# The end of the last batch in a macaron transformer kernel: an addition moved ahead on VectorE, a bias moved from GpSimd to VectorE, and fewer dummy transposes on TensorE

## Chip, cores and metric

One Trainium2 chip, all eight of its cores. Each core computes four of the 32 batches by itself; no data passes between cores. The metric is the device time of the slowest core, in microseconds, lower is better.

## What is computed

The input is x, (32, 256, 128) in fp32. The reference, cut to what matters:

```python
x = x + 0.5 * ffn0(layernorm(x))        # token-mixing FFN, sigmoid gate
x = x + attn0(layernorm(x))             # one head of size 128
x = x + 0.5 * ffn0(layernorm(x))
x = x + 0.5 * ternary(layernorm(x))     # w_ternary * alpha, plus bias
x = x + attn1(layernorm(x))             # 16 heads of size 64
x = x + 0.5 * ternary(layernorm(x))     # the last layer
```

For the last layer the kernel does not normalise x first. The ternary weight is centred in the setup, so that the mean falls out, and the layer is x + bias/2 + rstd * (x W'), with rstd the reciprocal deviation of each token. So the product needs x transposed, and rstd can be computed beside it.

## The kernel before

A core holds its four batches of x in SBUF as [128 tokens, batch, 2 halves, 128]. The first five layers (each batch is a chain of steps over five engines) fill about the first quarter of the span. Then comes attn1 as a pipeline over 32 pairs of heads (`Pair(n)`, batch `n // 8`, pair `n % 8` of the batch): keys and queries are projected and split into high and low parts, moved by DMA into `qk_parts`, row maxima are taken, scores, exp, and `weigh` multiplies the probabilities with the values. Each pair has an even and an odd head, whose results stand in banks 6 and 7, with the denominator as a 129th column.

The results reach x in two ways. VectorE's `divide(t, par)` takes the reciprocal of the denominators (L1392) and, for every even head and for the last odd head of a batch, adds head times reciprocal onto x, one half of the tokens at a time (L1398). The other seven odd heads of a batch are divided by ScalarE into `o_odd` (L1351) and summed by GpSimd into `odd_sum` (L1461), which starts from the output bias. VectorE adds `odd_sum` onto x once per batch (L1387), ahead of the reciprocal of the last odd head.

After a batch's last pair its ternary layer runs: `finish` on VectorE takes statistics and moments (L1405, L454), TensorE transposes x (L1293, "tern turn"), ScalarE copies the result to `xT` (L1344), TensorE projects (L1298, "tern project"), GpSimd adds the bias (`add_bias`, L471) and then computes the deviation (`ln_deviation`: L459 adds epsilon, L461 raises to the power -1/2), and VectorE applies `tern_update` (L706), after which SyncE stores the batch (L1502). For batches 0 to 2 this lies beside the pairs of the next batch. For batch 3 nothing lies beside it. Ahead of its transposes TensorE runs KEEP_WARM dummy transposes of the identity (L1290).

The order of each engine's work is made at build time by a planner: every step has a cost (`part_us`), the steps it needs (`part_ready`), and each engine's list is written out from the best of four passes. Semaphore counts say who waits for whom: `x_added` counts additions onto x, `added(n)` is its value after pair n. GpSimd's last steps stand in the order bias, deviation.

Of the kernel before, what the change touches and what calls it, by code (L numbers as in the profile page):

```python
# [20 lines left out]
ALU = mybir.AluOpType  # L21
# [4 lines left out]
BATCH, S, C = 32, 256, 128  # L26
# [10 lines left out]
ATTN0_SCALE = float(1.0 / np.sqrt(8.0).astype(np.float32))  # L37
ATTN1_SCALE = float(1.0 / np.sqrt(D))
EPS = 1e-5
WARM_UP, KEEP_WARM = 16, 25  # L40

# [45 lines left out]
def macaron_kernel(nc, x_in, w_qkv0, w_proj0, b_proj0, W_r, W_k, W_v, mu_r, mu_k,  # L89
                   W_qkv1, b_qkv1, W_out1, b_out1, w_tern, alpha, bias_tern, pos_t, x_out):  # L90
    ctx = ExitStack()
    with ctx:
# [602 lines left out]
        def turn_x(pe, s, out):  # L695
# [2 lines left out]
                mm = pe.transpose(out[:, j, :], x[:, s, j, :], ident[:, :])  # L698
            return mm

        def tern_update(dve, q, s, y):
            dve.wait_ge(q["y_ready"], s + 1)
            dve.wait_ge(q["rstd"], s + 1)
            dve.wait_ge(q["bias_added"], s + 1)
            for j in range(J):
                dve.scalar_tensor_tensor(out=x[:, s, j, :], in0=y[:, j, :], scalar=rstd[:, s, j:j + 1],  # L706
                                         in1=x[:, s, j, :], op0=ALU.mult, op1=ALU.add).then_inc(q["updated"], 1)
# [104 lines left out]
        def on_dve(t, par):  # L812
            return par == 0 or t.pr == PAIRS - 1

        def added(n):

            return J * (n + 1) + (J + 1) * ((n + 1) // PAIRS)
# [41 lines left out]
        def has_part(engine, name, t):  # L859
            if name in ("misc 0", "misc 1"):  # L860
                use = misc_use(t, int(name[-1]))
                if engine == "dve":
                    return bool(use) and use[0] == "tern project"
                return bool(use) and (engine == "pe" or use[0] != "tern project")
            if name in ("finish", "deviation", "bias"):
                return t.pr == FINISH_AT and 0 <= t.b - 1 < NB
            if name == "store":
                return bool(misc_use(t, 0)) and misc_use(t, 0)[0] == "tern project"
            if name in ("divide odd", "add odd"):
                return t.exists and not on_dve(t, 1)  # L870
            return t.exists
# [2 lines left out]

        def part_us(engine, name, t):
            if name == "odd" and on_dve(t, 1):
                return PART_US["dve", "even"] + 0.44
            if name[:4] != "misc":
                return PART_US[engine, name.split()[0]]
            if engine == "pe":  # L880
                return MISC_US[misc_use(t, int(name[-1]))[0]]
            return PART_US["act", "misc"] if engine == "act" else PART_US["dve", "tern"]
# [11 lines left out]
        def misc_done(engine, use):  # L894
            noted.append(((engine, *use), HOPS[engine]))
            return misc_end.get((engine, *use), NEVER) + HOPS[engine]
# [11 lines left out]
        def b_at(b):  # L908
            return (b + 1) * PAIRS + FINISH_AT

        def misc_ready(engine, t, place):
            what, part, b = misc_use(t, place)
            if engine == "act" and what == "values" and b > 0:
                return max(misc_done("pe", (what, part, b)), done("pe", "weigh odd", (b - 1) * PAIRS + (part // J + 1) * PG - 1))
            if engine == "dve":
                return max(misc_done("pe", (what, part, b)), done("pool", "bias", b_at(b)), done("pool", "deviation", b_at(b)))
            if engine != "pe":
                return misc_done("pe", (what, part, b))
            free_at = misc_freed(t, place)
            if what == "values":  # L920
                return max(free_at, layer_end(b, END) + HOPS["dve"])
            if what == "tern turn":
                return max(free_at, done("dve", "odd", (b + 1) * PAIRS - 1))
            return max(free_at, misc_done("act", ("tern turn", 0, b)))

        def part_ready(engine, name, t):
# [54 lines left out]
            if name == "weigh odd":  # L981
                free_at = odd_done(n - 1) if apart(t) else done("dve", "even", n)
                if n == APART_FROM:
                    free_at = max(free_at, *(layer_end(s, END) + HOPS["dve"] for s in range(NB)))
                return max(done("act", "exp 1", n), free_at)
            if name == "even":
                return done("pe", "weigh even", n)
            if name == "odd" and on_dve(t, 1):
                return max(done("pe", "weigh odd", n), done("pool", "add odd", n - 1))
            if name == "odd":  # L990
                return done("pe", "weigh odd", n)
# [183 lines left out]
        def wait_o_read(eng, t, par):  # L1175

            if par == 0 or t.pr == PAIRS - 1:
                wait(eng, q["x_added"], (added(t.n) if par else added(t.n - 1) + J) if t.n >= 0 else 0)
            else:
                wait(eng, q["odd_divided"], J * (t.n - t.b) + J if t.n >= 0 else 0)  # L1180

# [198 lines left out]
        def attn1_dve(eng):  # L1380
            def divide(t, par):

                start = added(t.n - 1) + J * par
                if par and on_dve(t, par):
                    eng.wait_ge(q["odd_added"], (PAIRS - 1) * (t.b + 1))
                    eng.wait_ge(q["x_added"], start)
                    eng.tensor_tensor(x[:, t.b], x[:, t.b], odd_sum[:, t.b % 2], ALU.add).then_inc(q["x_added"], 1)  # L1387
                    start += 1
                eng.wait_ge(q["pv_ready"], 2 * t.n + par + 1)
                if par:  # L1390
                    wait(eng, q["odd_divided"], J * (t.n - t.b - 1))
                eng.reciprocal(rden1[:, t.slot, par, :], o_head(t, par)[:, :, C]).then_inc(q["rden_ready"], 1)  # L1392
                if not on_dve(t, par):
                    return
                eng.wait_ge(q["rden_ready"], 2 * t.n + par + 1)
                wait(eng, q["x_added"], start)
                for j in range(J):
                    eng.scalar_tensor_tensor(out=x[:, t.b, j, :], in0=o_head(t, par)[:, j, 0:C],  # L1398
                                             scalar=rden1[:, t.slot, par, j:j + 1], in1=x[:, t.b, j, :],
                                             op0=ALU.mult, op1=ALU.add).then_inc(q["x_added"], 1)  # L1400

            def finish(b):
                for j in range(J):
                    eng.wait_ge(q["x_added"], added((b + 1) * PAIRS - 1) - (J - 1 - j))
                    eng.bn_stats(stats[:, b, j, :], x[:, b, j, :]).then_inc(t_f["stats"], 1)  # L1405
                ln_moments(eng, t_f, b)

            def reduce(t, par):
                eng.wait_ge(q["max_scored"], 2 * t.n + par + 1)
                wait(eng, q["mT_ready"], t.n - 1)  # L1410
                eng.tensor_reduce(nm1[:, t.slot, :, M_ROW[par]], halves(MAX_BANK, S), AX_X, ALU.max,  # L1411
                                  negate=True).then_inc(q["max_ready"], 1)

            def part(name, t):
                if name in ("maxima 0", "maxima 1"):
                    reduce(t, int(name[-1]))
                elif name == "rest of queries":
                    eng.wait_ge(q["q_hi_ready"], t.n + 1)
                    eng.scalar_tensor_tensor(out=q_lo[:, t.at], in0=banks[Q_BANK][:, 0:S],
                                             scalar=bqk[:, 0, t.pr:t.pr + 1], in1=q_hi[:, t.at].bitcast(F32),  # L1420
                                             op0=ALU.add, op1=ALU.subtract).then_inc(q["q_lo_ready"], 1)
                elif name == "misc 0":
                    tern_update(eng, t_f, t.b - 1, halves(MISC))
                elif name == "sums":
                    if t.n == 0:
                        eng.wait_ge(u["bqk_ready"], 1)
                        eng.wait_ge(u["attn1_b_loaded"], 16 * 4)
                    eng.wait_ge(q["k_ready"], t.n + 1)
                    wait(eng, q["k_lo_ready"], t.n - 1)
                    wait(eng, q["k_hi_ready"], t.n - 1)  # L1430
                    eng.scalar_tensor_tensor(out=k_sum[:, t.slot, :], in0=banks[K_BANK][:, 0:S],
                                             scalar=bqk[:, 1, t.pr:t.pr + 1], in1=pos[:, :], op0=ALU.add,
                                             op1=ALU.add).then_inc(q["k_sum_ready"], 1)
                elif name in ("even", "odd"):
                    divide(t, int(name == "odd"))
                elif name == "finish":
                    finish(t.b - 1)
            return part
# [130 lines left out]
```

## Time and profile before

| | us |
|---|---|
| median of 3 runs | 244.14 |
| lowest and highest run | 243.40, 244.46 |
| profiled execution: span of its slowest core (core 1) | 241.7 |
| its fastest cores' span (cores 2 and 4) | 238.5 |
| TensorE busy in that span | 224.7 (93%) |
| VectorE busy | 154.4 (64%) |
| ScalarE busy | 148.9 (62%) |
| GpSimd busy | 81.4 (34%) |

For the profiled execution the page gives the span from the first to the last instruction and no kernel time of its own. The median of the runs is 2.44 us above that span, which is taken as what lies around it. PE is TensorE, DVE is VectorE, ACT is ScalarE, POOL is GpSimd, SP is SyncE. In a timeline a row may merge several instructions of the same kind ("x2"), with the time from the first one's start to the last one's end; the last matmul's end is modelled.

### The profile page before, as it was taken

The numbers are of one execution on the slowest core, as the hardware profiler recorded it, in microseconds if no ns is written. First come the engines' busy times: TensorE is split into PE (matmuls) and PEld (weight loads), VectorE is DVE, ScalarE is ACT, GpSimd is POOL, SyncE is SP. The second block draws the span as 40 slices with busy tenths as digits, with TensorE's granted clock in tenths as the row PEclk, the third lists the DMA queues.
The fourth block names the chain that finished last, engine by engine and source line by source line (L and its number), as shares of the span: only waits on it lengthen the run. The fifth ranks groups of instructions, "written<-read, shape, count | busy, mean of one in ns | idle before, by whom it ended". The sixth has DMA issues, their size and how long they took to land.

```text
span 241.7 us, 6725 instructions; the slowest of 8 cores (238.5 to 241.7 us)
## 1 busy us (share of the span) xinstructions
PE 224.7 (93%) x1653; PEld 207.3 (86%) x1653; DVE 154.4 (64%) x478; ACT 148.9 (62%) x376; POOL 81.4 (34%) x136
## 2 busy tenths in 40 slices
PE   6779998999999999999989999999999999999892
PEld 5659976877889989999979999999999999999781
DVE  4555785667877677577784755687566666665541
ACT  4315675554657777777746767666776776766420
POOL 4552362123535234253342213315233223521212
PEclk9988999999999999999999999999999999999999
DMA  4793000000599586555975464683875668655000
GB/s 119 84 246 130 4 1 0 4 0 0 127 227 215 135 214 138 132 133 130 213 182 130 113 174 106 161 194 87 193 188 150 149 170 205 158 131 133 0 1 23
DMA packets 18573, 29.61 MB, mean 123 GB/s; under 512 B 2510, under 2 KB 14312, under 8 KB 18408
## 3 DMA queue, kind: packets, MB, share of 16 engines
q1 hardware_dynamic: 18388, 29.12, 50.5%
q8 instruction: 15, 0.25, 0.4%
q14 instruction: 22, 0.18, 0.2%
q10 hardware_dynamic: 148, 0.07, 0.1%
HBM read 3.49 MB, written 0.52 MB: 17 GB/s over the span
## 4 chain that ended last, share of the span: by engine, by line
PE 82%; issue 5%; ACT 4%; DMA 3%; DVE 3%; SPq 1%; POOL 1%; DVEq 0%; ACTq 0%; POOLq 0%
PE bank L1257 24%; PE bank L1211 7%; PE bank L1235 7%; PE bank L1236 6%; PE bank L1283 3%; PE bank L1284 3%; PE bank L1193 3%; PE bank L1285 3%; PE bank L1194 3%; PE bank L1195 3%; DMA w_raw<-in_L_ffn_W_v 2%; PE bank L520 2%; PE bank L614 2%; DMA qk_parts<-halves_of 2%; PE bank L478 2%
## 5 line engine op out<-in xcount | busy, mean ns | idle before, releaser
L1257 PE MATMUL bank<-v,w_raw 128*128 128x129 f32 x512 | 68.5, 278 | 1.8 <-ACT w_raw L1331 0.6
L1411 DVE TENSOR_REDUCE nm<-bank 128x2 fp32r<-128x512 f32 x64 | 44.1, 690 | 33.5 <-PE bank L1211 33.0
L1257 PEld LDWEIGHTS bank<-v,w_raw 128*128 128x128 f32 x512 | 62.1, 191 | 3.8 <-issue 3.1
L1331 ACT ACTIVATE w_raw<-bank 128x512 f32<-128x512 f32 x64 | 37.7, 596 | 9.6 <-PE bank L1236 9.6
L1461 POOL TENSOR_TENSOR odd_sum<-o_odd,odd_sum 128x256 f32<-128x256 f32 x24 | 17.4, 727 | 55.6 <-ACT o_odd L1351 55.6
L1443 POOL TENSOR_TENSOR halves_of<-k_sum,halves_of 128x256 fp32r<-128x256 f32 x32 | 23.5, 734 | 36.8 <-ACT halves_of L1370 36.5
L1235 PE MATMUL bank<-qk_parts 128*128 128x256 f32 x128 | 34.6, 294 | 0.8 <-ACT qk_parts L1359 0.8
L1236 PE MATMUL bank<-qk_parts 128*128 128x256 f32 x128 | 33.0, 281 | 0.0
L1359 ACT CAST qk_parts<-bank 1x256 fp32r<-1x256 f32 x64 | 23.2, 362 | 13.2 <-PE bank L1220 12.2
L1211 PE MATMUL bank<-qk_parts 128*128 128x256 f32 x128 | 27.7, 298 | 1.5 <-ACT qk_parts L1359 1.1
L1398 DVE SCALAR_TENSOR_TENSOR x<-bank,rden,x 128x128 f32<-128x128 f32 x72 | 22.0, 347 | 6.2 <-DVE rden L1392 6.0
L1235 PEld LDWEIGHTS bank<-qk_parts 128*128 128x128 f32 x128 | 24.2, 189 | 1.2 <-issue 0.9
L1376 ACT ACTIVATE halves_of<-bank,bqkv 128x256 fp32r<-128x256 f32 x32 | 15.2, 474 | 15.8 <-PE bank L1195 15.6
L1211 PEld LDWEIGHTS bank<-qk_parts 128*128 128x128 f32 x128 | 19.7, 189 | 5.8 <-issue 5.1
L1236 PEld LDWEIGHTS bank<-qk_parts 128*128 128x128 f32 x128 | 24.3, 190 | 0.1
L1340 ACT COPY v<-bank 128x512 f32<-128x512 f32 x32 | 18.6, 582 | 6.0 <-PE bank L1285 5.8
L1193 PE MATMUL bank<-x_hi,wqk_hi 128*128 128x256 f32 x64 | 20.3, 318 | 0.4 <-DVE x_lo L775 0.4
L1392 DVE RECIPROCAL rden<-bank 128x2 f32<-128x2 f32 x64 | 10.7, 167 | 12.9 <-PE bank L1257 11.0
L1351 ACT ACTIVATE o_odd<-bank,rden 128x128 f32<-128x128 f32 x56 | 17.1, 355 | 2.8 <-DVE rden L1392 2.8
L461 POOL TENSOR_TENSOR rstd<-var_eps,minus_half 128x2 f32<-128x2 f32 x24 | 17.4, 726 | 3.9 <-POOL var_eps L459 0.4
L1194 PE MATMUL bank<-x_lo,wqk_hi 128*128 128x256 f32 x64 | 18.0, 282 | 0.0
L1195 PE MATMUL bank<-x_hi,wqk_lo 128*128 128x256 f32 x64 | 18.0, 281 | 0.0
(144 smaller groups left out, 425.8 us busy)
## 6 DMA issues: line engine op xcount, KB each, us to landing
qk_parts<-halves_of SPq DMA_DIRECT2D x64, 256.0 KB, 3.8
qk_parts<-halves_of SPq DMA_DIRECT2D x64, 128.0 KB, 2.5
w_raw<-in_L_attn_W_qkv SPq DMA_DIRECT2D x1, 1536.0 KB, 15.9
wout<-in_L_attn_W_out SPq DMA_DIRECT2D x1, 512.0 KB
out<-x SPq DMA_DIRECT2D x4, 128.0 KB, 3.3
x<-in_x SPq DMA_DIRECT2D x1, 384.0 KB, 5.5
w_raw<-in_L_attn_w_qkv SPq DMA_DIRECT2D x1, 192.0 KB, 4.3
x<-in_x SPq DMA_DIRECT2D x1, 128.0 KB, 2.2
```

The lines of the kernel that those rows point to most:

```text
L1193: eng.matmul(out, wqk_hi[:, z, cols], x_hi[:, t.b, :], start=True, stop=False)
L1194: eng.matmul(out, wqk_hi[:, z, cols], x_lo[:, t.b, :], start=False, stop=False)
L1195: eng.matmul(out, wqk_lo[:, z, cols], x_hi[:, t.b, :], start=False, stop=True).then_inc(q["k_ready"] if z else q["q_ready"], 1)
L1211: mm = eng.matmul(halves(MAX_BANK, S)[:, j, :], q_twice[:, par, t.at, j * P:(j + 1) * P], k_parts[:, par, t.at, :], start=True, stop=True)
L1235: eng.matmul(out, k_parts[:, par, t.at, keys], q_twice[:, par, t.at, :], start=True, stop=False)
L1236: mm = eng.matmul(out, k_ones[:, par, t.at, keys], q_rest[:, par, t.at, :], start=False, stop=True)
L1257: mm = eng.matmul(o_head(t, par)[:, j, :], p1[:, t.slot, par, c, j * P:(j + 1) * P], v1[:, c, 2 * t.pr + par, :], start=(c == 0), stop=(c ...
L1331: eng.activation(p1[:, t.slot, par, :, :], halves(S_BANK[par], S), ACT.Exp, scale=ATTN1_SCALE).then_inc(q["exp_ready"], 1)
L1359: eng.copy(q_rest[row:row + 1, par, t.at, :], banks[MAX_BANK][row:row + 1, 0:S]).then_inc(q["mT_copied"], 1)
L1398: eng.scalar_tensor_tensor(out=x[:, t.b, j, :], in0=o_head(t, par)[:, j, 0:C], scalar=rden1[:, t.slot, par, j:j + 1], in1=x[:, t.b, j, :], ...
L1411: eng.tensor_reduce(nm1[:, t.slot, :, M_ROW[par]], halves(MAX_BANK, S), AX_X, ALU.max, negate=True).then_inc(q["max_ready"], 1)
L1443: eng.tensor_tensor(k_lo[:, t.at], k_sum[:, t.slot, :], k_hi[:, t.at].bitcast(F32), ALU.subtract).then_inc(q["k_lo_ready"], 1)
```

## The change

For the last batch alone (pair 31, `sum_first`), VectorE adds `odd_sum` onto x ahead of the last even head, and no longer between the last even and the last odd head; the planner's costs and needs follow. For the last batch the bias is added by VectorE, behind the moments, and GpSimd's step "bias" is left out there. KEEP_WARM is 8, not 25.

```diff
-WARM_UP, KEEP_WARM = 16, 25
+WARM_UP, KEEP_WARM = 16, 8
...
+        def tern_bias_dve(dve, q, s):
+
+            dve.wait_ge(q["t_ready"], s + 1)
+            dve.wait_ge(q["moments"], J * (s + 1))
+            dve.tensor_tensor(x[:, s], x[:, s], btern_b[:, :].unsqueeze(1).to_broadcast([P, J, C]),
+                              ALU.add).then_inc(q["bias_added"], 1)
...
+        def sum_first(t):
+
+            return t.n == NB * PAIRS - 1
...
-                return t.pr == FINISH_AT and 0 <= t.b - 1 < NB
+                return t.pr == FINISH_AT and 0 <= t.b - 1 < (NB - 1 if name == "bias" else NB)
...
         def wait_o_read(eng, t, par):
 
             if par == 0 or t.pr == PAIRS - 1:
-                wait(eng, q["x_added"], (added(t.n) if par else added(t.n - 1) + J) if t.n >= 0 else 0)
+                summed = J + int(sum_first(t))
+                wait(eng, q["x_added"], (added(t.n) if par else added(t.n - 1) + summed) if t.n >= 0 else 0)
...
                 start = added(t.n - 1) + J * par
-                if par and on_dve(t, par):
+                if on_dve(t, 1) and par == int(not sum_first(t)):
                     eng.wait_ge(q["odd_added"], (PAIRS - 1) * (t.b + 1))
                     eng.wait_ge(q["x_added"], start)
                     eng.tensor_tensor(x[:, t.b], x[:, t.b], odd_sum[:, t.b % 2], ALU.add).then_inc(q["x_added"], 1)
+                if on_dve(t, 1) and (par or sum_first(t)):
                     start += 1
...
                 elif name == "misc 0":
+                    if t.b == NB:
+                        tern_bias_dve(eng, t_f, t.b - 1)
                     tern_update(eng, t_f, t.b - 1, halves(MISC))
```

How it moves instructions: the orders of ScalarE and SyncE stay, and so do those of the other three up to the end of the last batch. VectorE's end was this (RECIPROCAL of bank6 is the last even head, pair 31; that of bank7 on the first row is the odd head of pair 30, the later one the odd head of pair 31):

```order
L1392 RECIPROCAL rden1<-bank7 128x2 [waits b_pv_ready,b_odd_divided]
L1392 RECIPROCAL rden1<-bank6 128x2 [waits b_pv_ready]
L1398 SCALAR_TENSOR_TENSOR x<-bank6,rden1,x 128x128 [waits b_rden_ready,b_x_added]
L1398 SCALAR_TENSOR_TENSOR x<-bank6,rden1,x 128x128
L1387 TENSOR_TENSOR x<-x,odd_sum 128x256 [waits b_odd_added,b_x_added]
L1392 RECIPROCAL rden1<-bank7 128x2 [waits b_pv_ready,b_odd_divided]
L1398 SCALAR_TENSOR_TENSOR x<-bank7,rden1,x 128x128 [waits b_rden_ready,b_x_added]
L1398 SCALAR_TENSOR_TENSOR x<-bank7,rden1,x 128x128
L1405 BN_STATS stats<-x 128x6 [waits b_x_added] x2
L454 BN_AGGR moments<-stats 128x2 [waits tf_stats] x2
L706 SCALAR_TENSOR_TENSOR x<-bank3,rstd,x 128x128 [waits tf_y_ready,tf_rstd,tf_bias_added]
```

With the change:

```order
L1410 RECIPROCAL rden1<-bank7 128x2 [waits b_pv_ready,b_odd_divided]
L1404 TENSOR_TENSOR x<-x,odd_sum 128x256 [waits b_odd_added,b_x_added]
L1410 RECIPROCAL rden1<-bank6 128x2 [waits b_pv_ready]
L1416 SCALAR_TENSOR_TENSOR x<-bank6,rden1,x 128x128 [waits b_rden_ready,b_x_added]
L1416 SCALAR_TENSOR_TENSOR x<-bank6,rden1,x 128x128
L1410 RECIPROCAL rden1<-bank7 128x2 [waits b_pv_ready,b_odd_divided]
L1416 SCALAR_TENSOR_TENSOR x<-bank7,rden1,x 128x128 [waits b_rden_ready,b_x_added]
L1416 SCALAR_TENSOR_TENSOR x<-bank7,rden1,x 128x128
L1423 BN_STATS stats<-x 128x6 [waits b_x_added] x2
L454 BN_AGGR moments<-stats 128x2 [waits tf_stats] x2
L705 TENSOR_TENSOR x<-x,btern_b 128x256 [waits tf_t_ready,tf_moments]
L713 SCALAR_TENSOR_TENSOR x<-bank3,rstd,x 128x128 [waits tf_y_ready,tf_rstd,tf_bias_added]
```

The addition of `odd_sum` now stands ahead of the last even head's reciprocal, right behind the reciprocal of pair 30's odd head, and the bias is a new instruction between the moments and the update. GpSimd's end was this:

```order
L1443 TENSOR_TENSOR halves_of<-k_sum,halves_of 128x256 [waits b_k_hi_ready]
L1461 TENSOR_TENSOR odd_sum<-o_odd,odd_sum 128x256 [waits b_odd_divided,b_odd_added] x4
L471 TENSOR_TENSOR x<-x,btern_b 128x256 [waits tf_t_ready,tf_stats]
L459 TENSOR_SCALAR var_eps<-moments 128x2 [waits tf_bias_added,tf_moments]
L461 TENSOR_TENSOR rstd<-var_eps,minus_half 128x2 [waits tf_var_ready]
L92 UNCONDITIONAL_BRANCH [waits tf_rstd]
```

With the change:

```order
L1463 TENSOR_TENSOR halves_of<-k_sum,halves_of 128x256 [waits b_k_hi_ready]
L1481 TENSOR_TENSOR odd_sum<-o_odd,odd_sum 128x256 [waits b_odd_divided,b_odd_added] x4
L459 TENSOR_SCALAR var_eps<-moments 128x2 [waits tf_moments]
L461 TENSOR_TENSOR rstd<-var_eps,minus_half 128x2 [waits tf_var_ready]
L92 UNCONDITIONAL_BRANCH [waits tf_rstd]
```

The bias is gone from GpSimd, and the deviation waits for the moments alone. On TensorE only the dummy transposes ahead of the last two transposes are fewer, 8 for 25.

## Rows read from the trace of the kernel before

**Rows 1.** All cores: span and mean granted TensorE clock.

```profile
core 1: 241.7 us, clock 0.993
...
core 4: 238.5 us, clock 1.000
```

**Rows 2.** The chain that ended last, core 1: start us, us, what.

```profile
233.32 2.73 PE bank L1290 x25
```

**Rows 3.** Timeline of TensorE, core 1, at the end: start us, us, operation.

```profile
231.30 2.02 PE L1257 MATMUL bank<-v,w_raw 128*128 128x129 f32 x16 [0.56 <-ACT w_raw L1331]
233.16 2.89 PE L1290 MATMUL bank<-ident 128*128 128x128 f32 x25
235.89 0.38 PE L1293 MATMUL bank<-ident,x 128*128 128x128 f32 x2
236.99 0.68 PE L1298 MATMUL bank<-wT,xT 128*128 128x128 f32 x4 [0.72 <-ACT xT L1344]
```

**Rows 4.** Timeline of GpSimd, core 1, at the end.

```profile
230.40 0.73 POOL L1461 TENSOR_TENSOR odd_sum<-o_odd,odd_sum 128x256 f32<-128x256 f32 x1 [2.67 <-ACT o_odd L1351]
236.48 0.72 POOL L471 TENSOR_TENSOR x<-x,btern_b 128x256 f32<-128x256 f32 x1 [5.35 <-PE bank L1293]
237.42 0.22 POOL L459 TENSOR_SCALAR var_eps<-moments 128x2 f32<-128x2 f32 x1 [0.22 <-POOL x L471]
238.08 0.71 POOL L461 TENSOR_TENSOR rstd<-var_eps,minus_half 128x2 f32<-128x2 f32 x1 [0.44 <-POOL var_eps L459]
```

**Rows 5.** Timeline of VectorE, core 1, at the end.

```profile
232.53 0.17 DVE L1392 RECIPROCAL rden<-bank 128x2 f32<-128x2 f32 x1 [3.51 <-PE bank L1257]
232.88 0.61 DVE L1398 SCALAR_TENSOR_TENSOR x<-bank,rden,x 128x128 f32<-128x128 f32 x2 [0.17 <-DVE rden L1392]
233.59 0.43 DVE L1387 TENSOR_TENSOR x<-x,odd_sum 128x256 f32<-128x256 f32 x1
234.13 0.17 DVE L1392 RECIPROCAL rden<-bank 128x2 f32<-128x2 f32 x1
234.48 0.61 DVE L1398 SCALAR_TENSOR_TENSOR x<-bank,rden,x 128x128 f32<-128x128 f32 x2 [0.17 <-DVE rden L1392]
...
235.40 0.37 DVE L454 BATCH_NORM_AGGREGATE moments<-stats 128x2 f32<-128x6 f32 x2
238.96 0.61 DVE L706 SCALAR_TENSOR_TENSOR x<-bank,rstd,x 128x128 f32<-128x128 f32 x2 [3.19 <-POOL rstd L461]
```

**Rows 6.** Timeline of ScalarE, core 1, its last instruction.

```profile
236.36 0.37 ACT L1344 COPY xT<-bank 128x256 f32<-128x256 f32 x1 [4.86 <-PE bank L1293]
```

**Rows 7.** Timeline of VectorE and GpSimd early on, moments to deviation.

```profile
3.75 0.37 DVE L454 BATCH_NORM_AGGREGATE moments<-stats 128x2 f32<-128x6 f32 x2
4.29 0.22 POOL L459 TENSOR_SCALAR var_eps<-moments 128x2 f32<-128x2 f32 x1 [2.31 <-DVE moments L454]
```

**Rows 8.** Timeline, both engines, two places where their instructions overlap, core 1.

```profile
35.20 0.67 DVE L351 TENSOR_TENSOR wqk_lo<-w_raw,wqk_hi 128x512 fp32r<-128x512 f32 x1
35.39 1.06 POOL L461 TENSOR_TENSOR rstd<-var_eps,minus_half 128x2 f32<-128x2 f32 x1
...
46.48 0.42 DVE L574 TENSOR_TENSOR x<-x,work 128x256 f32<-128x256 f32 x1
46.70 0.29 POOL L459 TENSOR_SCALAR var_eps<-moments 128x2 f32<-128x2 f32 x1 [8.50 <-DVE moments L454]
```

**Rows 9.** The line of the power, all 24: min/median/max ns, and idle ahead.

```profile
L461 POOL TENSOR_TENSOR rstd<-var_eps,minus_half x24: 707/707/1057, 4.7 to 238.1; 128x2 f32<-128x2 f32 x24
...
  POOL var_eps L459: 0.4, 1
```

**Rows 10.** Busy time by stretch, core 1 (PE, PEld, DVE, ACT, POOL; clock).

```profile
16.00:17.00 1.00, 0.38 (x2) 0.34 (x2) 0.87 (x7) 0.39 (x1) 0.17 (x1) 0.91 0.93 342
```

**Rows 11.** Timeline of TensorE, core 1: two transposes, at either clock.

```profile
18.42 0.63 PE L478 MATMUL bank<-ident,xn 128*128 128x128 f32 x2
...
22.06 0.38 PE L478 MATMUL bank<-ident,xn 128*128 128x128 f32 x2
```

More of the change, by code:

```diff
@@ L876, in part_us @@
             if name == "odd" and on_dve(t, 1):
+                return PART_US["dve", "even"] + (0.0 if sum_first(t) else 0.44)
+            if name == "even" and sum_first(t):
                 return PART_US["dve", "even"] + 0.44
@@ L915, in misc_ready @@
             if engine == "dve":
-                return max(misc_done("pe", (what, part, b)), done("pool", "bias", b_at(b)), done("pool", "deviation", b_at(b)))
+                bias_done = done("pool", "bias", b_at(b)) if b < NB - 1 else 0.0
+                return max(misc_done("pe", (what, part, b)), bias_done, done("pool", "deviation", b_at(b)))
             if engine != "pe":
@@ L985, in part_ready @@
                 return max(done("act", "exp 1", n), free_at)
+            if name == "even" and sum_first(t):
+                return max(done("pe", "weigh even", n), done("pool", "add odd", n - 1))
             if name == "even":
                 return done("pe", "weigh even", n)
-            if name == "odd" and on_dve(t, 1):
+            if name == "odd" and on_dve(t, 1) and not sum_first(t):
                 return max(done("pe", "weigh odd", n), done("pool", "add odd", n - 1))
```

## The prediction

> **What bounds the kernel now.** I read the cores' spans first. The slowest core, 1, has 241.7 us at a mean clock of 0.993, and core 4, which kept the full clock, 238.5 [rows 1]. All eight end with the same tail and all run the same program, so the change is costed on core 1's tail. The median of the runs shown is 244.14, so 2.44 us lie around that span.
>
> The chain that ended last is TensorE's through nearly all of attn1. The change leaves that alone: up to pair 31 no engine's order differs. Its last pieces are what matters. Behind the last weighing the chain runs through 25 dummy transposes, 2.73 us [rows 2], then two real ones, GpSimd's bias, epsilon and power, the update and the store. TensorE's timeline shows it: weighing from 231.30, dummies from 233.16, transposes from 235.89 to 236.27, projection 236.99 to 237.67 [rows 3]. GpSimd, whose last `odd_sum` ended at 231.13, starts the bias at 236.48, epsilon at 237.42 and the power at 238.08, which ends at 238.79 [rows 4]. VectorE had finished the moments at 235.77 and starts the update at 238.96, idle for 3.19 us on the power [rows 5]. So two things hold the end. The dummies hold the transposes back: x was complete at 234.48 + 0.61 = 235.09, and they began 0.80 later. And the deviation, which needs only the moments, queues behind a bias that needs the transposes: 237.42 against moments at 235.77.
>
> **The odd sum moved ahead.** VectorE is idle for 3.51 us ahead of the last even reciprocal [rows 5], and `odd_sum` is ready from 231.13 [rows 4], so the addition (0.43) runs at about 231.3 to 231.8, 0.7 us before that reciprocal at 232.53. It costs nothing there. If GpSimd's sum came over 0.7 us later, that cover would be gone and each further tenth would be paid. Behind it on VectorE only the even head waits; TensorE has no wait on it any more. What was between the even and the odd head goes: the odd reciprocal, now at 234.13, may start when VectorE has ended the even head, 232.88 + 0.61 = 233.49, and when the odd weighing is done. The 16 matmuls of the weighing take 2.02 with a last one of 0.27, so one starts every 0.117. The eighth ended at 231.30 + 0.82 + 0.27 = 232.39 and its reciprocal came 0.14 later [rows 3, 5]; the sixteenth ends at 233.32, so its reciprocal may start at 233.46. VectorE decides, 233.50: **0.63 us earlier**. x is complete at 234.46, the moments at 235.14.
>
> **The bias moved, and what it releases.** Early on, epsilon began 0.17 after the end of the moments (3.75 + 0.37 to 4.29) [rows 7]. With GpSimd empty since 231.1 it would now begin at 235.31, against 237.42. The power begins 0.15 behind it: the line of the power shows one gap ahead of it in 24, the 0.44 of this very place [rows 9]. I take the 0.15 of the other 23, since the instructions ahead of it change; the bound above is 0.44.
>
> The bias itself is a new wait on VectorE, for the transposes and the moments. Between two VectorE instructions that wait for one another lie 0.10 us (233.49 to 233.59) [rows 5], so it runs from 235.24 to 235.67, if x is transposed by then (below). Only the update stands behind it, which waits for the power for longer. So its own 0.43 us are hidden. But it reads both operands from SBUF while GpSimd starts epsilon 0.07 us after it, and the trace has such places [rows 8]. A like addition of 0.42 at 46.48 met epsilon at 46.70: it took 0.29 for 0.22, and ended 0.09 after the addition. One of 0.67 at 35.20 met the power at 35.39: 1.06 for 0.71. So epsilon would end at 235.67 + 0.09 = 235.76 instead of 235.53. The bounds are 0 and the 0.35 of the power; I take **0.23 lost**, since the row at 46.48 has the same two operations. The Trainium skill ("SBUF — State Buffer", section "SBUF: two separate sides") says that a VectorE instruction with two SBUF inputs and a GpSimd instruction that reads SBUF exclude one another, and whichever starts first holds the ports for its whole length. By that rule taken strictly epsilon would do all of its 0.22 behind the bias, 0.13 more than the rows give, and the end would come at 242.1 instead of 242.0.
>
> So the power runs from 235.91 to 236.62, and the update starts 0.17 later, as from 238.79 to 238.96 now: **236.79, 2.17 us earlier**. The store hangs on the update as before.
>
> **Eight dummies for 25.** They take 8 x 0.109 = 0.87 from 233.16 and are out at about 234.2, before x is complete. The 17 removed (1.86 us) buy only what x allows. The second transpose can begin after the odd head's second half at 234.46; the hop from VectorE to TensorE isn't in my rows, but from TensorE it is 0.09 to ScalarE and 0.21 to GpSimd [rows 3, 4, 6], and I take 0.18. The transpose ends at 234.64 + 0.27 = 234.91, against 236.27. The copy (0.37) follows 0.09 later, the projection 0.26 after that and ends 0.68 later [rows 3, 6]: 236.31, and 236.45 with 0.14 to VectorE. That is 0.34 before the power lets the update go, so it costs nothing; a delay of more than 0.34 would. It is also what is late next. The transposes are in at 234.91, ahead of the moments, so the bias doesn't wait for them.
>
> **The sum.** 238.96 - 236.79 = 2.17 us, all of it off the end of every core: a span of 239.5, and 244.14 - 2.17 = 242.0. Best case, no collision: 0.23 more, 241.7. Worst of the bounds, the gap of 0.44 stays and the power is hit by 0.35 as well: 2.17 - 0.29 - 0.35 = 1.53, 242.6. Half a per cent, about what a measurement of this kernel can tell from no change, is 1.22 us, and even the worst is above it.
>
> **Rivals.**
>
> A, GpSimd keeps more. The gap of 0.44 stays, or the power collides: 1.5 to 1.9 us gained, 242.2 to 242.6. For it: the gap stood on all cores in this place. Against: 23 of 24 gaps. Chance 0.14.
>
> B, TensorE's clock falls in the tail, since the dummies are gone. For it: the clock fell within 16 to 17 us, a stretch in which the engine was busy 0.38 [rows 10], and two transposes then took 0.63 where they take 0.38 later [rows 11]. By that ratio the transposes cost 0.25 more and the projection 0.45, and the projection reaches VectorE at 237.15: it decides, and 0.36 is lost, 242.3. Against: from 233.16 to 236.31 the engine would still be busy for about 2.2 of 3.15 us (dummies 1.04, two transposes 0.5, the projection 0.68), 0.7 of the time. The Trainium skill ("TensorE: Matmul & The Clock Gate", Part 1) ties the clock to how busy the engine has lately been, which speaks against taking dummies out; its rule by itself gives 242.3. Chance 0.04.
>
> C, the measurement hides it. The spans of cores 1 and 4 differ by 3.2 us, with mean clocks of 0.993 and 1.000 [rows 1]; core 1's clock fell at 16 to 17 us [rows 10], in layers that the change doesn't touch, and core 4's did not. If such falls hit the slowest core 1 to 3 us worse after than before, little or no change is seen: about 244. The three runs differ by 1.06 us, so it takes more than they showed. Chance 0.11.
>
> D, the other side: the same loss in the early layers, in most runs and large enough to pass the gain. It decides from 2.17 us, and to be slower by over half a per cent it takes 3.4, more than the whole spread between a core at full clock and the slowest one. 245.5 or more. Chance 0.04.
>
> That the change does not do what it says would be seen in the order; there the three edits stand as described, so I give it nothing of its own.
>
> **How the numbers follow.** Forecast 0.67, A 0.14, B 0.04, C 0.11, D 0.04. Faster by over 0.5%: 0.67 + 0.14 + 0.04 = 0.85; within 0.5%: 0.11; slower: 0.04. The predicted time is that of the forecast, 242.0. The range takes the bounds, 241.7 to 242.6, and half of the runs' spread of 1.06 on either side, as far as A and a part of C: 241.2 to 243.1.
>
> **What would show it.** On VectorE the addition of `odd_sum` near 231.4, inside the idle time; the odd reciprocal within 0.03 of the even head's end; the bias 0.1 behind the moments. On GpSimd epsilon 0.17 behind the moments, longer than 0.22, and the power 0.15 behind it. The update still waits for the power, and starts 2.17 us nearer to the weighing's start: 5.5 us behind it instead of 7.66. If it waits for TensorE's projection, or the granted clock is below 1.00 after the weighing, B is right. If the update is near 5.5 and the time is not down by 2, the loss is in the early layers and C is right. The prediction is wrong if the power still begins behind the transposes, or if the odd sum delays the even head.

## The result, and the profile after

The changed kernel took 242.06 us (median of 11 runs) and the kernel before 243.75 (11 runs). The ratio is 0.9931, 95% interval 0.9909 to 0.9954: 1.68 us faster, between 1.1 and 2.2. Two of the changed kernel's 11 runs (244.48 and 248.46) stood apart from the other nine, whose median is 241.90, and the ratio is that of the undisturbed runs.

The forecast was a gain of 2.17 and 242.0 us. The sign is right. That the time is met almost to the digit is partly luck: the forecast started from 244.14, the median of the three runs then known, and the 11 runs of the kernel before have 243.75, from which a gain of 2.17 leads to 241.58. Two steps of the working missed by about 0.3 us each, both on the side of too much gain.

Spans of whole kernels are poor witnesses of a change of this size: within the profiled execution the cores' spans run from 237.0 to 240.9 us, as they ran from 238.5 to 241.7 before. The tail is a good one. Counted from the start of the last weighing, it repeats on all eight cores to 0.01 us as far as the update. Everything below is counted from there, unless it is a row, and "the update" is the first half of `tern_update`.

First the timeline of all engines at the end of the changed kernel, core 7, the slowest (start us, us, operation; the line numbers are those of the changed kernel, which answer to L1257, L1387, L1392, L1398, L1290, L1293, L1298 and L706 before):

```profile
232.08 2.02 PE L1274 MATMUL bank<-v,w_raw 128*128 128x129 f32 x16 [0.56 <-ACT w_raw L1348]
232.09 0.43 DVE L1404 TENSOR_TENSOR x<-x,odd_sum 128x256 f32<-128x256 f32 x1 [2.29 <-POOL odd_sum L1481]
233.32 0.17 DVE L1410 RECIPROCAL rden<-bank 128x2 f32<-128x2 f32 x1 [0.81 <-PE bank L1274]
233.67 0.61 DVE L1416 SCALAR_TENSOR_TENSOR x<-bank,rden,x 128x128 f32<-128x128 f32 x2 [0.17 <-DVE rden L1410]
233.94 1.04 PE L1307 MATMUL bank<-ident 128*128 128x128 f32 x8
234.65 0.17 DVE L1410 RECIPROCAL rden<-bank 128x2 f32<-128x2 f32 x1 [0.38 <-issue]
235.00 0.61 DVE L1416 SCALAR_TENSOR_TENSOR x<-bank,rden,x 128x128 f32<-128x128 f32 x2 [0.17 <-DVE rden L1410]
235.49 0.56 PE L1310 MATMUL bank<-ident,x 128*128 128x128 f32 x2 [0.51 <-DVE x L1416]
...
235.92 0.37 DVE L454 BATCH_NORM_AGGREGATE moments<-stats 128x2 f32<-128x6 f32 x2
236.14 0.37 ACT L1361 COPY xT<-bank 128x256 f32<-128x256 f32 x1 [3.85 <-PE bank L1310]
236.39 0.42 DVE L705 TENSOR_TENSOR x<-x,btern_b 128x256 f32<-128x256 f32 x1
236.45 0.45 POOL L459 TENSOR_SCALAR var_eps<-moments 128x2 f32<-128x2 f32 x1 [4.53 <-DVE moments L454]
236.76 0.68 PE L1315 MATMUL bank<-wT,xT 128*128 128x128 f32 x4 [0.71 <-ACT xT L1361]
237.04 0.71 POOL L461 TENSOR_TENSOR rstd<-var_eps,minus_half 128x2 f32<-128x2 f32 x1
237.92 0.61 DVE L713 SCALAR_TENSOR_TENSOR x<-bank,rstd,x 128x128 f32<-128x128 f32 x2 [1.11 <-POOL rstd L461]
238.60 0.33 SPq L1522 DMA_DIRECT2D out<-x  x1
```

Read against [rows 3, 4, 5]. The odd sum lies in VectorE's idle time. The dummies are out at 234.98 and the transposes wait for x, no longer the other way round. Epsilon stands right behind the moments and meets the bias: 0.45 for 0.22. The update still waits for the power (1.11 of idle, named so) and starts at 237.92 - 232.08 = 5.84, where it started at 7.66: 1.82 earlier. The forecast had 5.49. What is missing is the idle time of 0.38 ahead of the odd reciprocal, put down to "issue", that is to nothing that the profile shows. The chain of work that ended last, same kernel and core, has it too:

```profile
233.67 0.50 DVE x L1416 x2
...
234.24 0.41 issue
234.65 0.18 DVE rden L1410
```

And a second thing is missing behind the update: the span ends 2.96 to 3.07 after the update's start, where before it was 2.68 to 2.70. So by the medians of the eight cores the tail gets 10.34 - 8.82 = 1.52 shorter, not 1.82. The weighing itself began at 228.16 to 231.30 before and at 228.21 to 232.08 after, over the cores of the two profiled executions: nothing in them shows a loss of the early layers of the size that rivals C and D need.

### The profile page after: what moved, and what is told of

It is laid out like the page before. It is cut to its first block, busy times and chain, and to the rows that moved or that the text cites. A ratio compares the mean times of both kernels' runs of the same rounds, so it can differ in the third digit from the quotient of the medians.

```text
span 240.9 us, 6690 instructions; the slowest of 8 cores (237.0 to 240.9 us)
## 1 busy us (share of the span) xinstructions
PE 220.4 (92%) x1636; PEld 203.2 (84%) x1636; DVE 155.5 (65%) x479; ACT 149.0 (62%) x376; POOL 81.0 (34%) x135
## 4 chain that ended last, share of the span: by engine, by line
PE 74%; DMA 8%; issue 5%; SPq 4%; ACT 3%; DVE 3%; POOL 0%; DVEq 0%; ACTq 0%; POOLq 0%
PE bank L1274 23%; PE bank L1228 7%; DMA w_raw<-in_L_attn_W_qkv 7%; PE bank L1252 7%; PE bank L1253 6%; PE bank L1300 3%; PE bank L1301 3%; PE bank L1210 3%; PE bank L1302 3%; PE bank L1211 3%; PE bank L1212 3%; DMA qk_parts<-halves_of 2%; PE bank L1237 1%; PE bank L391 1%; PE bank L614 1%
```

## Experiments

Two theories of the 0.38 stood at the start. One: VectorE's instruction stream stalls at a fixed place (an instruction comes late though nothing that it waits for is missing), which had lain under the odd sum before the change. The other: the odd reciprocal waits for something real that the move brought up. For the gap of 0.44 on GpSimd [rows 9] the same question was open. The first three kernels undo one edit each; the others move the stream or go further. This is what all of them gave, as medians of the eight cores, counted from the start of the last weighing:

| kernel | odd reciprocal | update | end of the span | time (runs) |
|---|---|---|---|---|
| before | 2.84 | 7.66 | 10.34 | 243.75 (11) |
| changed | 2.57 | 5.84 | 8.82 | 242.06 (11) |
| `u_dummies25` | 2.57 | 6.62 | 9.60 | 243.69 (1) |
| `u_bias_pool` | 2.57 | 6.66 | 9.35 | 242.86 (1) |
| `u_sum_late` | 2.84 | 6.10 | 9.09 | 241.28 (1) |
| `p_pad8` | 2.20 | 5.47 | 8.46 | 241.39 (9) |
| `p_pad1` | 2.57 | 5.84 | 8.82 | 241.33 (1) |
| `g_pads` | 2.20 | 5.47 | 8.17 | 241.25 (1) |
| `n_dummies0` | 2.57 | 5.84 | 8.88 | 240.84 (1) |
| `f_eps_dve_pad8` | 2.20 | 5.27 | 7.96 | 241.26 (9) |

Beside the first four of the experiments the kernel before had 242.79 (12 runs), beside the others 243.21 (14 runs). The times of single runs say little of the tail: `u_sum_late` has the longer tail and the shorter time than the changed kernel. What follows rests on the traces, one profiled execution per kernel.

**25 dummies again** (`u_dummies25`).

```diff
-WARM_UP, KEEP_WARM = 16, 8
+WARM_UP, KEEP_WARM = 16, 25
```

> The change with 25 dummy transposes again; the odd sum stays ahead and the bias stays on VectorE. Measured from the start of the last weighing, the update starts at 5.84 us in the changed kernel and at 7.66 before. Theory (the dummies hold the transposes back, and with the deviation freed the projection is what the update would wait for): the dummies are out 1.86 us + 1.04 after 1.86, so about 4.6, where the transposes now start at 3.41; they start 1.2 later, the projection ends at 6.5 and the update starts at about 6.75 to 6.95, waiting for the projection: 0.9 to 1.1 of the 1.82 us are lost. Rival (the deviation alone holds the end, the dummies are harmless): the update stays at 5.84 and waits for the power.

Timeline of core 1 of that kernel, where the weighing began at 232.49, from the moments on:

```profile
236.32 0.37 DVE L454 BATCH_NORM_AGGREGATE moments<-stats 128x2 f32<-128x6 f32 x2
236.85 0.22 POOL L459 TENSOR_SCALAR var_eps<-moments 128x2 f32<-128x2 f32 x1 [4.53 <-DVE moments L454]
237.07 0.38 PE L1310 MATMUL bank<-ident,x 128*128 128x128 f32 x2
237.22 0.71 POOL L461 TENSOR_TENSOR rstd<-var_eps,minus_half 128x2 f32<-128x2 f32 x1
...
237.63 0.42 DVE L705 TENSOR_TENSOR x<-x,btern_b 128x256 f32<-128x256 f32 x1 [0.94 <-PE bank L1310]
238.18 0.68 PE L1315 MATMUL bank<-wT,xT 128*128 128x128 f32 x4 [0.72 <-ACT xT L1361]
239.10 0.61 DVE L713 SCALAR_TENSOR_TENSOR x<-bank,rstd,x 128x128 f32<-128x128 f32 x2 [1.05 <-PE bank L1315]
```

The update starts at 6.62 and waits for the projection: 0.78 lost, by the theory's mechanism, somewhat less than its 0.9 to 1.1, since transposes queued behind dummies take 0.38 and not 0.56. The rival falls. The row of epsilon gives something for nothing: the bias now comes later than it, at 237.63, and epsilon takes 0.22 again. So its 0.45 is the collision with the bias. And there is a third thing in these rows: the power is under way when the bias begins beside it, for 0.30 us, and neither is longer for it (0.71 and 0.42), on all eight cores. Here the engine that came second was not held.

**The bias on GpSimd again** (`u_bias_pool`): the two lines that call `tern_bias_dve` are out, the step "bias" is back on GpSimd for all four batches, and the planner counts it again.

```diff
-                return t.pr == FINISH_AT and 0 <= t.b - 1 < (NB - 1 if name == "bias" else NB)
+                return t.pr == FINISH_AT and 0 <= t.b - 1 < NB
```

> The change with the last batch's bias on GpSimd again, ahead of the deviation; 8 dummies, odd sum ahead. Theory: the bias waits for the transposes (end 3.97 us behind the weighing's start in the changed kernel, then 0.21 to GpSimd), takes 0.73, then 0.22 and 0.22 for epsilon, the power 0.71 and 0.17 to the update: 6.4 with the usual gap of 0.15 ahead of the power, 6.65 if the gap of 0.44 is back. It would be back if it belongs to the place in GpSimd's instruction stream, since this puts the same instructions at the same places as before the change; a rival theory of that gap (that it comes of the bias waiting long on TensorE) gives it too, and one by chance gives 0.15. So 0.55 to 0.8 of the 1.82 us are lost.

Timeline of core 3, where the weighing began at 231.96, GpSimd's last instructions and the update:

```profile
237.08 0.22 POOL L459 TENSOR_SCALAR var_eps<-moments 128x2 f32<-128x2 f32 x1 [0.22 <-POOL x L471]
237.74 0.71 POOL L461 TENSOR_TENSOR rstd<-var_eps,minus_half 128x2 f32<-128x2 f32 x1 [0.44 <-POOL var_eps L459]
238.62 0.61 DVE L713 SCALAR_TENSOR_TENSOR x<-bank,rstd,x 128x128 f32<-128x128 f32 x2 [2.46 <-POOL rstd L461]
```

The gap of 0.44 is back, on all eight cores, and the update starts at 6.66: 0.82 lost, as the theory had it with the gap. So it isn't chance. And behind the update's start the span lasts 2.67 to 2.70 again.

**The odd sum late again** (`u_sum_late`).

```diff
-            return t.n == NB * PAIRS - 1
+            return False
```

> The change with the odd sum between the last even and the last odd head again; 8 dummies, bias on VectorE. In the changed kernel the odd reciprocal starts 0.38 us behind the even head's end, in which it waits for nothing that the profile shows; my forecast had 0.01. Theory (a stall of the instruction stream at a fixed place of VectorE's program, ahead of that reciprocal, which lay under the odd sum before): the reciprocal starts at 2.83 us behind the weighing's start as before the change, against 2.57 now, so the update starts at 6.10: moving the sum is worth 0.26, not 0.63. Rival (the stall is made by the moved sum, through the matmuls or the bank): the reciprocal comes later than 2.83 or the same stall shows elsewhere.

Timeline of core 2, VectorE:

```profile
232.11 0.61 DVE L1416 SCALAR_TENSOR_TENSOR x<-bank,rden,x 128x128 f32<-128x128 f32 x2 [0.17 <-DVE rden L1410]
...
232.82 0.43 DVE L1404 TENSOR_TENSOR x<-x,odd_sum 128x256 f32<-128x256 f32 x1
233.37 0.17 DVE L1410 RECIPROCAL rden<-bank 128x2 f32<-128x2 f32 x1
```

The weighing began at 230.53, so the odd reciprocal starts at 2.84 and the update at 6.10, both as expected. Moving the sum is worth 0.27. The trace has one record for each instruction of an engine, waits included. In these records the reciprocal begins 0.43 behind the start of the wait ahead of it, in this kernel, before the change and after it alike. With the late sum those 0.43 lie beside the addition.

**Eight met waits on VectorE** (`p_pad8`): waits for a count that the semaphore has already reached, so that they hold nothing up, ahead of the odd sum, where VectorE idles.

```diff
+                    for _ in range(8 if sum_first(t) else 0):
+                        eng.wait_ge(q["odd_added"], (PAIRS - 1) * (t.b + 1))
```

> The change with eight more waits on VectorE ahead of the odd sum, all met already, in a stretch in which VectorE is idle for 2.3 us. They do no work; they shift all later instructions of VectorE by eight places. Theory (the stall of 0.38 us ahead of the odd reciprocal sits at a fixed place of the instruction stream, as a page boundary would): it now falls on the wait ahead of the even reciprocal, where VectorE idles anyway; the odd reciprocal starts 0.01 to 0.03 behind the even head's end, and the update at 5.47 to 5.50 behind the weighing's start, not 5.84. Rival (the reciprocal waits for something real, such as the odd weighing's end reaching VectorE late): the gap of 0.38 stays and the update stays at 5.84, or comes later for the added waits. The time against the kernel before: ratio 0.992 or 0.993 by the rival, 0.991 by the theory, which three rounds can't tell apart; the profile can.

Timeline of core 0, VectorE:

```profile
233.17 0.61 DVE L1418 SCALAR_TENSOR_TENSOR x<-bank,rden,x 128x128 f32<-128x128 f32 x2 [0.17 <-DVE rden L1412]
...
233.79 0.17 DVE L1412 RECIPROCAL rden<-bank 128x2 f32<-128x2 f32 x1
...
237.06 0.61 DVE L713 SCALAR_TENSOR_TENSOR x<-bank,rstd,x 128x128 f32<-128x128 f32 x2 [1.11 <-POOL rstd L461]
```

The gap is gone, with eight instructions more and nothing taken away. The weighing began at 231.59: reciprocal at 2.20, update at 5.47. The forecast's tail, 7.66 - 2.17 = 5.49, is this within 0.02. The ratio to the kernel before is 0.993, interval 0.990 to 0.996, which can't be told from the change's own.

**One met wait** (`p_pad1`): the same diff with 1 for 8.

> The change with one more met wait on VectorE ahead of the odd sum. Theory (the stall is tied to a place in the instruction stream): it moves by exactly one instruction, from between the second wait and the odd reciprocal to between that reciprocal's two waits; the reciprocal still starts at 2.55 to 2.6 behind the weighing's start and the update at 5.82 to 5.86, since both waits stand ahead of it. In the trace the second wait comes about 0.37 later than now against the first. Rival (the eight waits helped by something else, such as the later start of the odd sum): one wait moves nothing, and the stall stays right ahead of the reciprocal.

Timeline of core 7, VectorE, where the weighing began at 230.93:

```profile
233.50 0.17 DVE L1412 RECIPROCAL rden<-bank 128x2 f32<-128x2 f32 x1 [0.38 <-issue]
```

It moved by one instruction, as the place theory has it. In the trace's records of core 7 the first wait of the odd reciprocal is passed at 232.99, the second at 233.43, 0.44 later where 0.07 is usual, and the reciprocal follows at 233.50: 2.57, and the update at 5.84, unchanged. In the changed kernel the waits lie 0.07 apart and the reciprocal 0.43 behind the second. Both times it is VectorE's record 1083, counted from 0, that comes late.

**Pads on both engines** (`g_pads`): the eight waits on VectorE, and seven on GpSimd ahead of its last deviation.

```diff
+                    for _ in range(7 if t.b == NB else 0):
+                        eng.wait_ge(q["odd_added"], (PAIRS - 1) * NB)
                     ln_deviation(eng, t_f, t.b - 1)
```

> The change with the eight met waits on VectorE and, new, seven met waits on GpSimd ahead of its last deviation, in a stretch in which GpSimd is idle for over 4 us. Behind the last update's start the span lasts 2.7 us before the change and with the bias on GpSimd, and 2.97 to 3.0 in each kernel with the bias on VectorE (the changed one, 25 dummies, late sum, eight waits). Theory: GpSimd's instruction stream stalls at a fixed place (before the change ahead of the power, 0.29 longer than the other 23 gaps); taking four instructions from GpSimd ahead of the power put that place into the end of the program, behind the store, where all engines wait for GpSimd. With seven more instructions it falls on the wait for the moments, where GpSimd idles: the update starts at 5.47 behind the weighing's start as with the eight waits alone, and the span ends 2.68 behind it (8.15), not 2.97 (8.44). Rival (the longer end belongs to the bias on VectorE or to the store itself): 2.97 stays.

Core 6, its span and its update, where the weighing began at 231.59:

```profile
core 6: 239.7 us, clock 0.990
237.05 0.61 DVE L713 SCALAR_TENSOR_TENSOR x<-bank,rstd,x 128x128 f32<-128x128 f32 x2 [1.10 <-POOL rstd L461]
```

The update starts at 5.47 and the span ends 2.67 to 2.70 behind it on seven cores (2.79 on the eighth): at 8.17 by the median. The longer end was GpSimd's stall, not the bias or the store. The records show it directly. GpSimd's record 320 is late wherever GpSimd isn't idle there. Before, and with the bias back on GpSimd, it is the power. In the changed kernel it is the very last instruction, GpSimd's step in the barrier that closes the program, where all engines wait for one another: 0.37 behind the one ahead of it, against 0.08 in this kernel and before. In this kernel record 320 is the wait for the moments, 3.6 us after the one ahead of it, and a stall there can't be seen. So the stall goes with the place, also where no bias waits for the transposes on GpSimd.

**No dummies at all** (`n_dummies0`): KEEP_WARM is 0.

> The change with no dummy transposes at all. Theory (eight or none makes no difference: the transposes wait for x, and the granted clock holds to the end): transposes at 3.41 behind the weighing's start, the update at 5.84, waiting for the power, granted clock 1.00 up to the end of the projection on most cores. Rival (the clock falls in the tail without them): on some cores the transposes take 0.7 to 0.8 instead of 0.56 and the projection over 1.0 instead of 0.68, so that the projection ends after 5.8 and the update comes at 6.1 or later.

On six cores the update stays at 5.84. On cores 1 and 5 it comes at 6.04 and 6.05. Busy time by stretch on core 1 (PE, PEld, DVE, ACT, POOL; then the clock), and its timeline:

```profile
231.80:233.40 1.60, 0.24 (x3) 0.05 (x2) 1.05 (x5) 0.00 (x0) 0.00 (x0) 1.00 0.02 5
233.40:234.70 1.30, 0.56 (x3) 0.30 (x3) 1.18 (x6) 0.37 (x1) 0.32 (x1) 1.00 0.00 0
234.70:235.80 1.10, 1.10 (x4) 0.81 (x4) 0.05 (x1) 0.00 (x0) 0.83 (x2) 0.53 0.00 0
```

```profile
234.69 1.11 PE L1315 MATMUL bank<-wT,xT 128*128 128x128 f32 x4 [0.71 <-ACT xT L1361]
236.05 0.61 DVE L713 SCALAR_TENSOR_TENSOR x<-bank,rstd,x 128x128 f32<-128x128 f32 x2 [1.31 <-PE bank L1315]
```

In the 2.9 us from 231.80 TensorE was busy for 0.80, with the end of the weighing and the two transposes, and the granted clock fell from 1.00 to 0.5 (1.2 GHz) as the projection began. The projection took 1.11 for 0.68, and the update waited for it. So the rival of the falling clock is real without dummies, on two of eight cores and for 0.2 us; the theory that none would do was wrong there. With eight dummies all cores kept 1.00 until the projection was over, in all seven kernels that have them, but the nearest fall came only 0.30 us later (at 5.66, in `p_pad1`).

**Epsilon on VectorE** (`f_eps_dve_pad8`): the eight waits, and for the last batch

```diff
+                if b == NB - 1:
+                    eng.wait_ge(t_f["moments"], J * (b + 1))
+                    eng.tensor_scalar(var_eps[:, b, :], moments[:, b, :, 1], EPS, None,
+                                      ALU.add).then_inc(t_f["var_ready"], 1)
```

on VectorE behind the moments, with only the power left on GpSimd.

> A version that should beat both: the change with the eight met waits on VectorE, and with epsilon added by VectorE right behind the moments (a 128x2 instruction) for the last batch, so that GpSimd has only the power. That takes GpSimd's 0.45 (epsilon, with the collision) and a hop out of the path and puts about 0.2 on VectorE in; it also leaves GpSimd's program too short to reach the place of its stall. The power would start at about 4.2 behind the weighing's start, together with the bias on VectorE. Theory: by the collision at 35.39 us of the kernel before it then ends 0.58 behind the bias, at 5.07, and the update starts at 5.2 to 5.3, held by power and projection alike (the projection ends at 4.99 and reaches VectorE's update 0.24 later); the span ends 2.68 behind it, 7.9 against 8.8 in the changed kernel and 10.35 before: ratio to before about 0.990, range 0.986 to 0.994. Rival (two instructions that read SBUF on both engines don't collide here, or the power isn't what is blocked): the power ends at 4.9 and the update starts at 5.23, waiting for the projection. If epsilon on VectorE costs more than the 0.45 it takes out, the update stays at 5.47.

Timeline of core 1, where the weighing began at 231.62:

```profile
235.57 0.17 DVE L1429 TENSOR_SCALAR var_eps<-moments 128x2 f32<-128x2 f32 x1
235.74 0.42 DVE L705 TENSOR_TENSOR x<-x,btern_b 128x256 f32<-128x256 f32 x1
235.88 0.84 POOL L1493 TENSOR_TENSOR rstd<-var_eps,minus_half 128x2 f32<-128x2 f32 x1 [4.43 <-DVE var_eps L1429]
235.94 0.68 PE L1315 MATMUL bank<-wT,xT 128*128 128x128 f32 x4 [0.71 <-ACT xT L1361]
236.90 0.61 DVE L713 SCALAR_TENSOR_TENSOR x<-bank,rstd,x 128x128 f32<-128x128 f32 x2 [0.73 <-POOL rstd L1493]
```

The power collides with the bias (0.84 for 0.71) and ends 0.56 behind it; at 35.39 us before it was 0.58 [rows 8]. The update starts at 5.27 and the span ends at 7.94 to 7.98 on seven cores (8.11 on the eighth): 2.38 us off the tail before the change, 0.86 off that of the changed kernel. The ratio to the kernel before is 0.9912, interval 0.9880 to 0.9944. That it beats the kernel before is shown; that it beats the changed one shows in the tail but not in the times, whose intervals overlap.

## Why the prediction came out as it did

- **What bounds the end**: right. The dummies held the transposes and the bias held the deviation. Each is worth about 0.8 by itself once the other is gone (0.78 and 0.82), and the two with the sum's 0.27 make 1.87, near the 1.82 that the three give together. That they nearly add up is chance, since they share one path: with 25 dummies the other two edits had already brought the update from 7.66 to 6.62, and with the bias on GpSimd to 6.66.
- **The odd sum moved ahead, 0.63 us earlier**: this term was mis-sized. The cover held and nothing waited for the sum, but the odd reciprocal came 0.27 earlier (2.84 to 2.57). I had the reciprocal free to start as soon as its data was; it comes 0.43 behind the start of the wait ahead of it, where 0.07 is usual, and most of that lay beside the addition until the addition went. A part of it stood in the rows of before, and I read over it. After the odd sum of another batch, in the kernel before, core 1:

```profile
158.54 0.41 DVE L1387 TENSOR_TENSOR x<-x,odd_sum 128x256 f32<-128x256 f32 x1
158.88 0.16 DVE L1392 RECIPROCAL rden<-bank 128x2 f32<-128x2 f32 x1
```

There the reciprocal starts 0.34 behind the sum's start, ahead of its end, and in [rows 5] 0.54. So about 0.2 of the forecast's 0.63 was stall already. With the pads, which take the stall away, the reciprocal comes at 2.20, just where the forecast had it (233.50 - 231.30).
- **The deviation**: right in place, and in its price. Moments to epsilon 0.16, epsilon 0.45 for the forecast's 0.22 + 0.23, the gap ahead of the power 0.14, the power to the update 0.17. The size from the row at 46.48 held, not the strict reading of the rule. By the rule of the Trainium skill ("SBUF — State Buffer", section "SBUF: two separate sides"), by which the one that starts first holds the ports for its whole length, epsilon would have ended 0.22 behind the bias; it ended 0.09 behind it. That a GpSimd instruction which meets a running bias is held until about its end agrees with epsilon here and with the power in `f_eps_dve_pad8`. That the one which starts first holds the ports to its end does not agree with `u_dummies25`, where the power came first and the bias ran beside it at its usual 0.42.
- **The gap of 0.44 would be gone**: right where I looked, and wrong for the sum. I took it as chance; it belongs to a place in GpSimd's stream, and came back in the closing barrier. So the step "the store hangs on the update as before" failed by 0.29.
- **The dummies**: right, out at 2.90 against a transpose at 3.41, at no cost, and the clock held. The projection ended at 237.44, and an update that waits for it starts 0.24 later (238.86 to 239.10 with 25 dummies), so the power let it go 0.24 after the projection would have; the forecast had 0.34. Rival B, which did not come, was overpriced by the runs: without any dummies the falling clock cost 0.20 on the two cores that it hit, not 0.36.
- **The sum**: 2.17 forecast; the tail got 1.82 shorter up to the update and 1.52 to the span's end, and the two stalls, 0.37 and 0.29, are the difference. With both moved away by pads that do no work, the tail ends at 8.17: 2.18 off. The measured 1.68 agrees with 1.52, and its interval barely holds 2.17. The measured time stands at the forecast's 242.0 because the 0.65 us of missing gain met a starting value that was 0.39 too high and a measured gain 0.16 above that of the tail, which is inside the interval.

Some 0.6 us of stalls was thus in the range only by way of rival A, which had the right gap and the wrong place. That the stalls come of fetching instructions is not measured; that they are tied to a place is. The Trainium skill ("Runtime: NRT & Kernel Launch", section "Instruction fetch mechanics") says that an engine's instructions are fetched in blocks of 256, and calls the cost of crossing into the next block mostly hidden. The traces neither show nor exclude it. On GpSimd record 64, 256 ahead of 320, does follow its wait by 0.46 us on every core, where 0.11 is usual, but so do records 72 (0.35) and 167 (0.46), all three with VectorE at work beside them. On VectorE none of the records 256, 512, 768 and 1024 ahead of 1083 shows a stall, so there is no spacing to read. What is measured is the price at the two places: 0.37 and 0.29 us.

## What to carry to other kernels

When work that covers an instruction is taken away, the instruction may uncover a stall of the stream that the rows hardly showed; a wait whose following instruction comes 0.4 us late on every core though the engine is idle, at the same count of instructions, is one, and a few met waits placed where the engine idles move it off the path. To find one ahead of a change, set the same pair of instructions at two places side by side: here the reciprocal came 0.54 behind the sum's start in the tail and 0.34 elsewhere. Removing instructions from an engine moves its next stall as well, possibly into the closing barrier, so look at what lies behind the last update too. For a change of 0.5% to 1%, count times from a mark near the edit: here the tail repeats to 0.01 us, while the spans differ by 4 us.

## What the runs showed that I had not expected

- A stall at a fixed place: 0.37 us over the usual gap on VectorE (record 1083) and 0.29 on GpSimd (record 320), in the same place on all eight cores. It was moved by one instruction with one added wait and hidden with eight or seven.
- The clock in the tail without dummies: on two of eight cores it fell to 1.2 GHz after a stretch of 2.9 us in which TensorE was busy for 0.80, and the projection took 1.11 to 1.13 us for 0.68; with eight dummies it fell on no core before the projection's end.
- A 128x2 instruction on GpSimd is held by VectorE's addition, and does not hold it: epsilon and the power, begun after the addition, ended 0.09 and 0.56 us behind it (0.45 for 0.22, 0.84 for 0.71), while the addition that began 0.41 us after the power took its usual 0.42. A large instruction on GpSimd does hold it: at 120.46 us of the kernel before (core 1) the addition of `odd_sum` took 0.79, begun 0.22 after a 128x256 addition on GpSimd.
- Two transposes queued behind other matmuls take 0.38 us, and 0.56 where each waits for its half of x.
